# One branch behind the store for the general path, mixed heads' keys whole in SBUF, feed forward weights issued in the first attention

### What does this kernel compute?

```python
x = layernorm(x + L0_attn(x))   # 4096 tokens, 256 features, windows of 128
x = layernorm(x + L0_ffn(x))    # 256 -> 1024, exact gelu, -> 256
x = layernorm(x + L1_attn(x))   # 16 heads of 16, all tokens
x = layernorm(x + L1_ffn(x))    # fp4 blocks of 16, 256 -> 704 -> 256

def L0_attn(x):
    qkv = layernorm(x)*ln_g + ln_b @ w_qkv.T          # 8 heads of 64
    # each window of 128 queries sees itself and the windows beside it
    sim = where(mask, NEG, rotate(q) @ rotate(k).T)
    return softmax(sim) @ v @ w_out.T

def L1_attn(x):
    slopes = 2.0 ** (-h/2)                            # head h of 16
    scores = q @ k.T / sqrt(16) - slopes[h]*abs(i-j)
    return softmax(scores) @ v @ W_out.T + b_out
```

### What was edited?

All general bodies leave their places between the stages and stand together behind the store of the output, under one branch on a flag made at the second check; if it is taken, everything is computed again from the tokens on. The first attention's count (9 steps on VectorE) is made at the start of the second attention's block. The weights of the first feed forward are issued by the first attention's DMA queue behind its last table, into a place of their own. The keys of the mixed heads get one tile that holds them all, loaded in whole runs of tiles during the even rounds; each of the late heads' queries has its own semaphore and is issued at the end of the even rounds. The zeroing of a part of `downT` goes from the second attention to the check behind it. `allow_name_mangling` and the sides of the tiles only place them.

```diff
 def windowed_attention(..., out_high, out_low, load_next):
                 sp.dma_start(turns[:, n%TURN_SLOTS, :, :], D['turned'][:, n]).then_inc(turns_loaded[n%TURN_SLOTS], 16)
+            load_next(sp)
...
+def load_ffn_weights(sp, D, weights, weights_loaded):
+    for n, (dst, name) in enumerate(zip(ffn_weights(weights), ('w1', 'w2'))):
+        sp.dma_start(dst, D[name].rearrange("(k p) n -> p k n", p=P)).then_inc(weights_loaded[n], 16)
...
 def near_attention(..., weights, first_check):
+        mixed_keys = sb("mixed_keys", [P, MIXED_TILES*P], BF16)
...
-            for piece in range(PIECES):
-                if piece >= 2: sp.wait_ge(scores_ready, groups_of(END_OF_ROUND[(piece-1)*PIECE_ROUNDS-1]))
-                if LOADED_BEFORE <= piece < EVEN_PIECES:
+            for piece in range(EVEN_PIECES):
+                if piece >= LOADED_BEFORE:
+                    sp.wait_ge(scores_ready, groups_of(END_OF_ROUND[(piece-1)*PIECE_ROUNDS-1]))
                     heads, part = divmod(piece, EVEN_PIECES//2)
                     load_quad_keys(sp, D, S, STREAMS[0][0][heads], part, key_rows[:, piece%2], keys_loaded[piece%2])
-                if piece >= EVEN_PIECES:
-                    for s in range(STRIPS):
-                        for r, h, t, n in runs_of(piece, s):
-                            load_head_keys(sp, D, S, h, t, n, key_rows[:, piece%2, s, r*P:(r+n)*P], keys_loaded[piece%2])
...
                 if piece == 2: load_weight_rows(sp)
+                if piece == 3: load_mixed_keys(FIRST_HEADS[:2], first_mixed_keys_loaded)
+                if piece == 4: load_mixed_keys(FIRST_HEADS[2:], first_mixed_keys_loaded)
                 if piece == EVEN_PIECES//2+1:
-                        load_head_queries(sp, D, S, h, query_rows[:, 0, :, s, :], slope_diag[:, 0, s], mixed_queries_loaded[0])
-                if piece == EVEN_PIECES+1:
-                    for s, h in enumerate(SECOND_HEADS[:3]):
-                        load_head_queries(sp, D, S, h, query_rows[:, 1, :, s, :], slope_diag[:, 1, s], mixed_queries_loaded[1])
-                if piece == EVEN_PIECES+2:
-                    sp.wait_ge(scores_ready, groups_of(END_OF_ROUND[LAST_ROUND[EARLY]]))
-                    load_head_queries(sp, D, S, MIXED[0][2], query_rows[:, 0, :, 0, :], slope_diag[:, 0, 0],
-                            mixed_queries_loaded[2])
+                    for s, h in enumerate(FIRST_HEADS): load_queries_of(h, s, 0, first_queries_loaded)
+                if piece == 6: load_mixed_keys(MIXED_HEADS[4:6], late_mixed_keys_loaded)
+                if piece == 7: load_mixed_keys(MIXED_HEADS[6:], late_mixed_keys_loaded)
+            sp.wait_ge(scores_ready, groups_of(END_OF_ROUND[EVEN_ROUNDS-1]))
+            for h in LATE_HEADS: load_queries_of(h, SECOND_HEADS.index(h), 1, late_queries_loaded[h])
+            sp.wait_ge(scores_ready, groups_of(END_OF_ROUND[LAST_ROUND[EARLY]]))
+            load_queries_of(THIRD, 0, 0, late_queries_loaded[THIRD])
...
         @block.vector
         def _(dve):
+            count_outside(dve, missing, 0, *first_check[:4], room, float(FIRST_COLUMNS+LAST_COLUMNS), missed[:, :])
...
 def program(nc, D, out, low=SAFE_LOW, high=SAFE_HIGH):
-        check_totals(nc, totals[:, :, :].rearrange("p t h -> p (t h)"),
-                sums[:, 0:TILES, :].rearrange("p t s -> p (t s)"), low, high, flag, "l0", load_weights)
-        restore_tokens(nc, D, X, flag)
-        windowed_attention_with_maxima(nc, D, X, sums, moments, moments_after, inv_dev, flag)
-        clear_semaphores(nc)
-        feed_forward(nc, D, X, sums, moments_after, inv_dev, weights, weights_loaded, tables_loaded, ready)
+                feed_forward(nc, D, X, sums, moments_after, inv_dev, weights, weights_loaded, tables_loaded, ready, True)
...
         check_totals(..., "l1", turn_weights(...))
-            find_maxima(nc, D, S, flag)
-            attention(nc, D, S, score_rows, V_all, attn, ident, flag)
         output_projection(nc, X, attn, sums, ident, out_weights)
         quantised_feed_forward(nc, D, X, sums, moments, inv_dev, ident, gateT, upT, downT)
         normalise_and_store(nc, X, sums, moments, inv_dev, out)
+        with nc.If(nc.values_load(flag[0:1, 0:1], min_val=0, max_val=MOST_OUTSIDE) > 0):
+            nc.all_engine_barrier()
+            clear_semaphores(nc)
+            load_tokens_and_weights(nc, D, X, sums, moments, (), (), ())
+            invert_deviations(nc, sums, moments, inv_dev)
+            windowed_attention_with_maxima(nc, D, X, sums, moments, moments_after, inv_dev)
...
+            find_maxima(nc, D, S, stored)
+            attention(nc, D, S, score_rows, V_all, attn, ident)
...
+            output_projection(nc, X, attn, sums, ident, out_weights)
+            quantised_feed_forward(nc, D, X, sums, moments, inv_dev, ident, gateT, upT, downT)
+            normalise_and_store(nc, X, sums, moments, inv_dev, out)
```

More of the change, by code:

```diff
@@ L110, with runs_of, mixed_loads_of @@
 PIECE_ROUNDS = KEY_PIECE//P
-PIECES = -(-len(ROUNDS)//PIECE_ROUNDS)
 EVEN_PIECES = EVEN_ROUNDS//PIECE_ROUNDS
[L115 to L132, removed]
+MIXED_HEADS = [h for place in range(3) for stream in MIXED for h in stream[place:place+1]]
+MIXED_AT = dict(zip(MIXED_HEADS, itertools.accumulate([0]+[len(near_tiles(h)) for h in MIXED_HEADS])))
+MIXED_TILES = sum(len(near_tiles(h)) for h in MIXED_HEADS)
+def runs_of(h):
+    tiles = near_tiles(h)
+    if len(tiles) == TILES: return [(0, TILES)]
+    front = tiles.index(TILES-sides(h))
+    return [(0, front), (TILES-sides(h), sides(h))]
+def mixed_loads_of(heads):
+    return sum(len(runs_of(h)) for h in heads)*(len(KEY_PARTS)+1)
+FIRST_COLUMNS = L0_HEADS*TILES+1
+LAST_COLUMNS = HEADS*OWN_TILES+2
+MOST_OUTSIDE = P*(FIRST_COLUMNS+LAST_COLUMNS)
 SAFE_LOW, SAFE_HIGH = 1e-25, 1e34
@@ L766, in _ @@
         def _(sp):
[L767 to L786, removed]
@@ L788, in _ @@
+            load_turns(0, 0)
+            load_turns(1, 1)
+            for n in range(2, RING):
+                sp.wait_ge(products_ready, n-1)
+                load_turns(n, n%2)
+            for s in range(2): sp.wait_ge(turns_loaded[s], 16*RING//2)
         @block.gpsimd
         def _(pool):
[L790 to L803, removed]
+            pool.memset(queries[:, :, :, :, :], 0.0).then_inc(cleared, 1)
@@ new lines, in _, with rotate @@
+            pool.wait_ge(cleared, 1)
+            def rotate(n, s):
+                pool.wait_ge(products_ready, n+1)
+                if n: pool.wait_ge(rotated, 3*n)
+                pool.tensor_tensor(keys[:, s, :, :], products[:, 0], products[:, 1], ALU.add).then_inc(rotated, 1)
+                for half in range(2):
+                    r = slice(64*half, 64*half+64)
+                    pool.wait_ge(rotated, 3*n+1+half)
+                    pool.tensor_tensor(queries[r, s, half, :, :], products[r, 2], products[r, 3],
+                            ALU.add).then_inc(rotated, 1)
@@ L805, in _ @@
+            for n in range(RING): rotate(n, slot_of(n))
         @block.tensor
         def _(pe):
[L807 to L828, removed]
[L829 to L913 removed]
@@ new lines, in _, with turn_xn, project_qk @@
+            pe.wait_ge(loaded, 16*NLOAD)
+            pe.wait_ge(cleared, 1)
+            def turn_xn(n):
+                pe.wait_ge(xn_ready, n+1)
+                for k in range(2):
+                    mm = pe.transpose(p_turn[:, k*P:k*P+P], xn[:, k*P:k*P+P], ident[:, :])
+                mm.then_inc(xn_turned, 1)
+            def project_qk(n):
+                pe.wait_ge(xnT_ready, 2*n+2)
+                if n: pe.wait_ge(products_ready, n)
+                for out, w in ((p_a, w_qk), (p_b, w_qk_turned)):
+                    for m in range(PAIRS):
+                        for k in range(2):
+                            mm = pe.matmul(out[:, m, :], w[:, k, m*P:m*P+P], xnT[:, k, :],
+                                    start=k == 0, stop=k == 1)
+                mm.then_inc(qk_ready, 1)
@@ new lines, in turn_out, with project_out @@
+            def turn_out(w, products):
+                pe.wait_ge(normed, w+1+1)
+                pe.wait_ge(products_ready, products)
+                for m in range(PAIRS):
+                    mm = pe.transpose(p_a[:, m, :], heads_out[:, m*P:m*P+P], ident[:, :])
+                mm.then_inc(out_turned, 1)
+            def project_out(w):
+                pe.wait_ge(outT_ready, w+1+3)
+                for m in range(PAIRS):
+                    mm = pe.matmul(p_turn[:, DIM:2*DIM], heads_outT[:, m*P:m*P+P], w_out0[:, m, :], start=m == 0,
+                            stop=m == PAIRS-1)
+                mm.then_inc(projected, 1)
@@ new lines, in project_v, with score @@
+            def project_v(n):
+                if n: pe.wait_ge(v_stored, n)
+                for k in range(2):
+                    mm = pe.matmul(p_v[:, :], xnT[:, k, :], w_v[:, k, :], start=k == 0, stop=k == 1)
+                mm.then_inc(v_ready, 1)
+            def score(i, j, h):
```

(240 more changed lines are left out.)

636 lines of the change are left out of this document (270 added, 366 removed).

### Where does the old version spend its time?

One profiled execution on the slowest core, in us unless ns is written; L12 is line 12 of the kernel. 1 busy time (PEld: TensorE's weight loads), 2 busy tenths in 40 slices (PEclk: granted clock), 3 DMA queues, 4 the chain that ended last, 5 costly groups with the idle time before them and its releaser, 6 DMA issues. The chain is left out here.

```text
span 1157.0 us, 17357 instructions; the slowest of 8 cores (1145.8 to 1157.0 us)
## 1 busy us (share of the span) xinstructions
PE 993.2 (86%) x6509; PEld 767.2 (66%) x6509; DVE 584.4 (51%) x1207; ACT 613.3 (53%) x812; POOL 351.7 (30%) x362
## 2 busy tenths in 40 slices
PE   0689999999999999990799999879899999689384
PEld 0469999999999999880689998867622323122253
DVE  5765666666666665324366555389500622202286
ACT  1365555555555555411655345134599888467131
POOL 3456555555555556311201000034300000000031
PEclk9989999999999999895799999989899999889689
DMA  7100000000000000004000000017573422220000
GB/s 211 57 11 10 10 10 14 11 11 10 10 11 10 10 6 1 1 2 112 2 1 2 1 1 1 2 55 194 142 144 54 91 48 58 59 50 22 6 0 19
DMA packets 38920, 42.50 MB, mean 37 GB/s; under 512 B 5569, under 2 KB 33185, under 8 KB 38817
## 3 DMA queue, kind: packets, MB, share of 16 engines
q1 hardware_dynamic: 38817, 41.17, 14.3%
HBM read 33.55 MB, written 7.60 MB: 36 GB/s over the span
## 5 line engine op out<-in xcount | busy, mean ns | idle before, releaser
L2248 ACT ACTIVATE probs<-scores 128x1536 f32<-128x1536 f32 x132 | 185.6, 1451 | 48.0 <-PE scores L2204 24.3
L500 PE MATMUL pf_out<-f_values,f_probs 128*128 128x65 f32 x1536 | 184.2, 274 | 0.0
L500 PEld LDWEIGHTS pf_out<-f_values,f_probs 128*128 128x128 f32 x1536 | 183.0, 194 | 0.0
L544 ACT ACTIVATE f_probs<-pf_scores 128x768 f32<-128x768 f32 (+2 forms) x136 | 105.3, 774 | 131.6 <-PE pf_scores L485 127.8
L381 POOL TENSOR_TENSOR f_probs<-f_probs,seen 128x512 f32<-128x512 f32 x128 | 146.2, 1163 | 34.9 <-ACT f_probs L544 34.7
L2215 PE MATMUL out_strips<-probs,V_all 128*32 128x512 f32 x792 | 109.3, 621 | 0.0
L485 PE MATMUL pf_scores<-queries_high,f_key_parts 128*128 128x384 f32 (+2 forms) x272 | 99.3, 367 | 9.3 <-ACT f_probs L544 6.7
L2198 PE MATMUL scores<-query_rows,key_rows 112*128 112x512 bf16 x332 | 92.0, 392 | 10.2 <-DMA key_rows<-k_parts 10.2
L2198 PEld LDWEIGHTS scores<-query_rows,key_rows 112*128 112x128 bf16 x332 | 25.2, 99 | 101.2 <-ACT probs L2248 66.5
L485 PE MATMUL pf_scores<-queries_low,f_key_parts 128*128 128x384 f32 (+2 forms) x272 | 90.0, 333 | 0.0
L608 DVE TENSOR_TENSOR f_products<-pf_qk,f_turns 128x512 f32<-128x512 f32 x132 | 83.9, 681 | 2.2 <-PE pf_qk L429 2.1
(11 more groups left out here) (232 smaller groups left out, 2168.0 us busy)
## 6 DMA issues: line engine op xcount, KB each, us to landing
k_parts<-parts SPq DMA_DIRECT2D x16, 384.0 KB, 5.9
key_rows<-k_parts SPq DMA_DIRECT2D x48, 128.0 KB
f_turns<-in_turned SPq DMA_DIRECT2D x34, 128.0 KB, 2.1
X<-in_x SPq DMA_DIRECT2D x8, 512.0 KB, 11.1
ffn_weights<-in_w SPq DMA_DIRECT2D x2, 1024.0 KB, 10.6
query_rows<-q_parts SPq DMA_DIRECT2D x24, 64.0 KB
w_qkv_whole<-in_w_qkv SPq DMA_DIRECT2D x1, 1024.0 KB, 13.2
key_rows<-in_kpos SPq DMA_DIRECT2D x8, 128.0 KB
```

The costliest lines, as they stand in the source:

```text
L500: mm = pe.matmul(outs[:, h//4, h%4, :], probs[:, n%4, h, w%3, :], values[:, n%VALUE_SLOTS, h, :], start=b == 0, stop=b == 2, skip_group_ch ...
L544: act.activation(probs[:, n%4, 2*pair:2*pair+2, slots[0]:slots[-1]+1, :].rearrange("p h s q -> p h (s q)"), p_scores[:, :, slots[0]*P:(slo ...
L2248: act.activation(probs[:, n%4, 0:(end-first)*BANK], scores[:, n%2, 0:end-first, :].rearrange("p a b -> p (a b)"), ACT.Exp).then_inc(exps_d ...
```

### How fast was the old version?

| what | value |
|---|---|
| time, median of 3 runs | 1157.86 us |
| the profiled execution's own time | 1158.83 us |
| its span (slowest core, core 3) | 1157.0 us |
| spans of the 8 cores | 1145.8 to 1157.0 us |
| TensorE matmul busy | 993.2 us (86%) |
| ScalarE busy | 613.3 us (53%) |
| VectorE busy | 584.4 us (51%) |
| GpSimd busy | 351.7 us (30%) |
| 530 to 540 us, core 3: TensorE busy, share of the DMA engines | 0.00 us, 0.80 |
| 1030 to 1050 us, core 3: TensorE busy, ScalarE busy | 16.19 us, 12.44 us |
| mean granted TensorE clock, core 3 | 0.944 |

### What was predicted before the run?

Bound by waits between stages and by key loads, not by an engine; 13 + 9 + 17 - 4 = 35 us less, so 1157.9 - 35 = 1123 us, range 1110 to 1138 us.

### Faster or slower?

New time over old: 0.972, so faster.

The changed kernel took 1128.6 us, median of 4 runs (1127.08 to 1128.9), beside 1157.42 us for the kernel before on the same chip. The ratio is 0.972, with a 95% interval of 0.965 to 0.980: faster by 2.8%. The two medians alone give 0.975; one of the four runs of the kernel before took 1171.51 us, which widens the interval. In some executions the cores of one die show a lower granted clock and take several per cent longer, and the medians and ratios here leave these out (1234.05 us of the kernel without its last branch, 1242.41 and 1293.98 us of the last experiment's). The profiled execution took 1127.08 us; the spans of the eight cores are 1118.5 to 1122.6 us.

What follows compares the result with a forecast made beforehand.

Steps and rivals of the forecast that it cites:

- The gap between the last statistics of the first attention and the first weight cast, 13 us less: Before the feed forward: with weights in SBUF, check moved, no branch, the cast starts about 1 us after the statistics.
- The gap between the last weight transposes and the output projection, 9 us less: Between 1073.2 and 1083.9 us: two skipped bodies leave, one block's entry stays, 9 of 10.7 us go.
- The mixed rounds, 17 us less: Second attention: queries start first, keys lie in SBUF, so waits of 9.6 us (queries) and 8.4 us (keys) give 17 us.
- strongest way to miss: Mixed keys loaded during even heads delay even keys and late queries, losing the 17 us; final branch costs double: 1144 us.
- The last branch, 4 us more: After the store: one branch where all engines read the flag adds some 4 us.
- the half of 10.7 us: Basis of the final branch's price: half the wait between last weight transposes and output projection, which held two skipped bodies.

Runs made afterwards that it cites:

- the last experiment: The kernel before, ring of pieces kept, with each mixed key load of 3 or 2 parts cut into one DMA per part: 1180.56 us, ratio 1.020.

### Why was the prediction right, and where it was wrong?

The prediction was 1123 us (1110 to 1138), faster; 1128.6 us was measured. The direction and the range held, and the gain was 28.8 us where 35 were forecast. One of its steps failed, the one on the second attention, and terms of both signs that stood in no step partly cancelled, so the total came out better than its parts.

The main cause of the gain is that three kinds of waiting were taken off the path: 13.5 us between the first attention and the feed forward, 9.9 us between the last weight transposes and the output projection, and 23.9 us in the mixed rounds of the second attention (heads 0 to 6 and 15), 47 us together. Against them, 15.9 us were given back in its even rounds (the heads 7 to 14, ahead of the mixed ones) and 6.6 us at and behind the store. These are means of the eight cores in the profiled executions.

- *The gap between the last statistics of the first attention and the first weight cast, 13 us less.* Measured: 14.0 to 0.5 us. The step was right, and it needed more than the bodies' leaving. With the general bodies dropped from the kernel before and nothing else, the gap was 9.6 us and the first cast waited for the weights' DMA; so the bodies alone were worth 4.4 us. The other 9.1 came with the early issue of the weights and the check of the totals, moved into the second attention, together: in that kernel VectorE's first step of the feed forward starts 5.4 us after the statistics, which leaves, as an estimate, 4.3 us to the weights and 4.8 to the check and the block's entry.
- *The gap between the last weight transposes and the output projection, 9 us less.* Measured 9.9, and the same 9.9 with the bodies merely dropped. Right.
- *The mixed rounds, 17 us less, with the whole keys loaded ahead at no cost.* This is the step that failed, twice. The mixed rounds themselves gained more, 98.0 to 74.1 us, and no wait on a DMA is left in them. In the kernel before the queue issued small loads there almost without a pause. With its key loads cut into more issues of the same bytes, the mixed rounds took 118.3 us and the kernel 1180.56, so the number of issues set that stretch. How the 23.9 us divide between the whole keys and the queries' earlier place no run separates. But the even rounds grew from 129.8 to 145.7 us. The second attention as a whole gained 8 us, not 17. The prediction had this as its strongest way to miss, and put it at nothing in the sum.
- *Why the even rounds grew.* The whole keys of a head are copied by DMAs from 3 or 2 parts, which run on about 3 of the 16 DMA engines (a share of 0.16 to 0.19 while TensorE waited), and the even heads' keys stand behind them there: their slowest landing took 19.3 us with a median of 5.2. With each part in a DMA of its own and the same bytes the even rounds took 130.8 us and the kernel 1115.69, so this one choice costs the change 12.9 us. The order of issue is the smaller part: with only the first mixed heads' queries moved behind the last even keys the kernel took 1126.39 us, as the even rounds fell to 139.5 us and the mixed ones rose to 78.5.
- *The last branch, 4 us more.* In the span it was 3.9 us, as priced, though the half of 10.7 us, from which the price was taken, is 5.4 and not 4. But 2.7 us more lie outside the span of the slowest core, which the prediction did not count. Without the branch 4.2 us of the first and 2.1 of the second went, and the kernel took 1123.2 us.
- *Not foreseen: 2.0 us less from the output projection to the store.* It comes with the second gap: with the general bodies merely dropped from the kernel before, the same stretch was 2.6 us shorter. The granted clock is the likely reason. In the kernel before, TensorE was busy for 0.41 us in the 10 us ahead of the projection and ran at a granted clock of 0.50, that is 1.2 GHz, from 1083 to 1090 us; with the bodies dropped the same core had 1.00 from 1068 us, where its projection begins. The windows of core 3 of the kernel before, and then of the changed one (start:end, length, busy us and count of TensorE, its weight loads, VectorE, ScalarE, GpSimd, then the granted clock, the share of the DMA engines, GB/s):

```profile
1084.00:1094.00 10.00, 8.19 (x24) 6.29 (x24) 3.08 (x8) 1.01 (x1) 2.25 (x1) 0.58 0.01 2
```

```profile
1045.00:1055.00 10.00, 4.75 (x24) 3.81 (x24) 4.32 (x16) 2.50 (x3) 2.56 (x2) 1.00 0.00 1
```

The same 24 matmuls were busy for 8.19 us at a clock of 0.58 and for 4.75 us at 1.00, that is 2.4 GHz.

### What carries over to other kernels?

When loads are moved into a stretch where DMA looks idle, ask what stands behind them in the same queue and on how many engines each copy runs: an idle share of 0.8 was here 13 idle engines and 3 with a backlog. A queue that issues many small loads can limit a stretch by issue alone, and the same edit (here more DMAs for the same bytes) then gains in one stretch and costs in the other. Where a gap has several reasons that run side by side, here skipped blocks, a check and a load issued late, price each by the wait that would be left without the others.

### What did the runs show of the hardware?

- Copies from 3 or 2 parts, 384 KB at most, kept about 3 of 16 DMA engines busy. The slowest of the copies behind them landed after 19.3 us with a median of 5.2, and after 10.8 us when the keys were cut by part. Six issues took 11.16 us while these engines were behind, instead of 3.71.
- Jumping over bodies that are not run cost 9.9 us for two blocks between stages, where 11 packets of code were fetched on one core, and 4.2 us in the span and 2.1 us outside it as one branch at the very end, where six were fetched.
- Two MB of weights, issued on each core about 2 us after the last statistics, held the first cast until 8.7 to 10.9 us after them. Issued inside the first attention they cost nothing that can be seen: its last statistics came at 524.4 us on average, beside 525.8.
